# Rotary attention's first part: loads for each head, maxima over four banks at once, one transfer of the maxima, sums on VectorE

## The chip, the cores and the metric

One program runs on the 8 NeuronCores of one Trainium2 chip, each core on its own data. The metric is the device time of the slowest core in microseconds. A core has five engines with a queue each: TensorE (PE in the profile, PEld its weight loads), VectorE (DVE), ScalarE (ACT), GpSimd (POOL), and SyncE (SP), which here issues all transfers. The engines meet only at semaphores.

## The reference, cut to what matters

The model adds eight residual blocks to `x` of 2 x 1024 x 128. The change touches the fifth, an attention of 16 heads with 8 features each and rotary position tables, without a mask:

```python
q = (x @ Wq.T + bq).reshape(b, l, H, HD).transpose(0, 2, 1, 3)
k = (x @ Wk.T + bk).reshape(b, l, H, HD).transpose(0, 2, 1, 3)
v = (x @ Wv.T + bv).reshape(b, l, H, HD).transpose(0, 2, 1, 3)
q = _apply_rope(q, cos, sin)
k = _apply_rope(k, cos, sin)
scores = jnp.einsum('bhsd,bhed->bhse', q, k) * scale
attn = jax.nn.softmax(scores, axis=-1)
out = jnp.einsum('bhse,bhed->bhsd', attn, v)
...
return out @ Wo.T + bo
```

It also touches the semaphores of the two sign-weight linear blocks, which compute `clip((x @ sign(w).T) * scale + bias)`.

## The kernel before

Each core works on one batch of 1024 tokens (`S`), in two groups (`NG`) of 512 (`GW`). The blocks are stages that follow one another: at the end of a stage each engine drains, adds to `stage_done` and waits for the others (`gate`), and SP waits for it before it issues a stage's transfers. The rotary attention is the fifth stage, class `Rope`. Each engine has its program written out by hand.

Its first part goes like this. After the layernorm (lines 184 to 203) TensorE multiplies the normalised input `nT` with four weights of `ra_w` (line 1865: q, q turned by pairs, k, k turned), once six constants have landed. VectorE multiplies the results with the cosine and sine tables (line 2034, `ra_on`), GpSimd adds the two products of q and of k (line 1814). To keep float32 precision in bf16 matmuls, each sum is split into three bf16 parts: ScalarE rounds (line 1988, `ra_pc`), VectorE subtracts what was rounded (line 2041). SP stores the parts in DRAM (`parts`, line 1778) and loads them back, rearranged by heads (line 1786): `ra_qs` and `ra_ks` hold, for a unit `u` of four heads, 72 rows of 9 combinations of parts times 8 features. The loads go in blocks of 24 rows (`b`), eight transfers for each unit, with one semaphore for each unit, because the combinations of `ra_ks` turn by one part from block to block.

Then comes the softmax's maximum. A row piece is 128 queries of a head against 512 keys: one matmul (line 1898) and one maximum on VectorE (line 2055). 32 pieces make one pass `z` (four heads, 512 queries; eight passes). The 16 maxima of a pass are negated, turned by TensorE (line 1905), copied by ScalarE (line 1993, `ra_mt`) and sent by four transfers (line 1801) to row 72 of `ra_qs`, where they meet a row of ones in `ra_ks`, so that the score matmul subtracts them. 44 pieces are computed ahead of the first pass, each with a dummy matmul beside it (`warm`, line 1870), then the loop runs: for each of eight key blocks `j`, two pairs of score matmuls (line 1915), two exponentials on ScalarE (line 2000), eight matmuls with the values (line 1928, as seen by the trace), and four row pieces of the pass ahead, in three PSUM banks that take turns (`RING`).

## Time and profile before

| | us |
|---|---|
| median of three runs | 1134.17 (1133.15 to 1135.43) |
| profiled execution | 1132.36 |
| its span, slowest core (core 5) | 1130.6 |
| spans of the eight cores | 1119.5 to 1130.6 |
| rotary attention, from its first transfer to the end of the stage | 653.5 to about 934 |
| its first row maximum | 699.1 |
| its first score matmul of the loop | 732.7 |

The times of a run include some two microseconds around the span. All rows are of the slowest core. In the trace's answers a row gives the start or the group, the line of the kernel, the operation and its operands (out<-in), and how often it ran; in brackets or behind a bar stands the idle time of the engine before it and what ended it.

### The profile page before, as it was taken

To read this page: it belongs to the slowest core of one execution; us is meant where nothing else is said; L and a number is where in the kernel's file an instruction comes from. 1 tells how busy PE (TensorE), PEld (TensorE's weight loads), DVE (VectorE), ACT (ScalarE), POOL (GpSimd) and SP (SyncE) were. 2 spreads that over 40 slices of the span, in tenths; PEclk is the share of its full clock that TensorE was granted. 3 is DMA by queue.
4 is the path that set the end of the run, shared out by engine and by line. 5 is a ranking of instruction groups with operands and counts; after the bars stand their busy time and mean duration, and the time that the engine had idled before them with its cause. 6 is when DMAs were issued, how large, how long until landed. Compare 5 with 4: busy or idle time off the path is not lost. (4 is left out here: it accounts for less than half of the span.)

```text
span 1130.6 us, 14990 instructions; the slowest of 8 cores (1119.5 to 1130.6 us)
## 1 busy us (share of the span) xinstructions
PE 942.5 (83%) x5785; PEld 476.0 (42%) x5785; DVE 609.8 (54%) x901; ACT 569.7 (50%) x809; POOL 124.6 (11%) x101
## 2 busy tenths in 40 slices
PE   5569777698998677789889677999999985799996
PEld 2336443344444233344444333622222222588885
DVE  1668555566655232556656343888888605434341
ACT  2433116677775324666777321076766762345442
POOL 1136844000000400000000030000000005000000
PEclk9889878999999878899999988999999998799999
DMA  6200014232140001331332027400000002200000
GB/s 220 73 1 1 0 36 119 64 88 72 38 95 20 14 1 35 83 82 33 90 83 50 1 82 128 78 1 1 1 1 1 1 1 85 44 1 1 1 1 8
DMA packets 20889, 48.98 MB, mean 43 GB/s; under 512 B 5465, under 2 KB 12049, under 8 KB 19473
## 3 DMA queue, kind: packets, MB, share of 16 engines
q1 hardware_dynamic: 20818, 48.01, 17.5%
q8 instruction: 47, 0.77, 0.3%
q14 instruction: 24, 0.20, 0.1%
HBM read 21.46 MB, written 1.72 MB: 21 GB/s over the span
## 5 line engine op out<-in xcount | busy, mean ns | idle before, releaser
L2055 DVE TENSOR_REDUCE ra_mx<-ps 128x1 f32<-128x512 f32 x256 | 162.1, 685 | 47.7 <-PE ps L1898 47.7
L2000 ACT ACTIVATE ra_pt<-ps 128x1024 f32<-128x1024 f32 x128 | 123.7, 1022 | 42.9 <-PE ps L1915 42.8
L1898 PE MATMUL ps<-ra_ks,ra_qs 72*128 72x512 bf16 x256 | 90.6, 385 | 9.3 <-DMA ra_ks<-parts 8.4
L1143 DVE TENSOR_TENSOR ab<-ps,rot 128x1024 f32<-128x1024 f32 x32 | 39.2, 1225 | 79.3 <-ACT sq L1051 55.4
L1915 PE MATMUL ps<-ra_qs,ra_ks 73*128 73x512 bf16 x256 | 75.6, 380 | 4.7 <-ACT ra_pt L2000 4.5
L882 PE MATMUL ps<-hA,wl 128*128 128x512 f32 x128 | 64.4, 626 | 7.2 <-DVE nT L203 6.5
L1928 PE MATMUL ps<-ra_pt,ra_vc 128*32 128x512 f32 x512 | 68.2, 605 | 0.6 <-ACT ra_pt L2000 0.6
L1065 ACT ACTIVATE pt<-ps 128x1024 f32<-128x1024 f32 x32 | 32.8, 1024 | 52.1 <-PE ps L905 51.7
L1429 PE MATMUL ps<-cm_qm,cm_kk 128*128 128x32 f32 (+7 forms) x256 | 55.5, 327 | 4.0 <-DVE cm_bm L1658 4.0
L1542 ACT ACTIVATE cm_pt<-ps 128x64 f32<-128x64 f32 (+3 forms) x64 | 26.2, 409 | 62.7 <-PE ps L1437 62.6
L968 PE MATMUL ps<-xcf,wl 128*128 128x512 f32 x96 | 47.7, 639 | 7.0 <-DVE xcf L1190 5.7
L1898 PEld LDWEIGHTS ps<-ra_ks,ra_qs 72*128 72x128 bf16 x256 | 21.0, 97 | 72.3 <-DVE ra_mx L2055 36.0
L1453 PE MATMUL ps<-cm_pt,cm_vc 128*128 128x32 f32 (+7 forms) x256 | 50.5, 325 | 0.0
L892 PE MATMUL ps<-sq,headw 64*64 64x512 f32 x256 | 36.6, 643 | 16.4 <-ACT pt L1065 16.4
L1161 DVE SCALAR_TENSOR_TENSOR qk<-ps,ab 128x1024 f32<-128x1024 f32 x32 | 39.2, 1225 | 20.4 <-ACT ps L1060 17.8
L1151 DVE TENSOR_TENSOR ab<-xw,rot 128x1024 f32<-128x1024 f32 x32 | 39.1, 1223 | 19.3 <-DMA xw<-xs 19.2
L1046 ACT ACTIVATE xs<-ps 128x1024 f32<-128x1024 f32 x32 | 32.8, 1024 | 32.1 <-PE ps L882 32.1
L514 ACT ACTIVATE m_ev<-ps 128x512 f32<-128x512 f32 x32 | 19.1, 597 | 56.2 <-PE ps L400 56.2
L1429 PEld LDWEIGHTS ps<-cm_qm,cm_kk 128*128 128x128 f32 x256 | 42.3, 195 | 11.9 <-issue 8.0
L1870 PE MATMUL ps<-ra_wo,ident 128*128 128x256 f32 (+1 forms) x132 | 46.6, 461 | 0.0
L928 PEld LDWEIGHTS ps<-vs,pt 128*64 128x64 f32 x512 | 34.1, 144 | 27.0 <-issue 27.0
L192 ACT ACTIVATE lns<-ps 128x512 f32<-128x512 f32 (+1 forms) x15 | 8.7, 583 | 72.5 <-PE ps L184 72.5
(267 smaller groups left out, 1842.0 us busy)
## 6 DMA issues: line engine op xcount, KB each, us to landing
xw<-xs SPq DMA_DIRECT2D x128, 128.0 KB, 2.3
vs<-va SPq DMA_DIRECT2D x24, 260.0 KB, 3.2
rot<-in_rot SPq DMA_DIRECT2D x2, 2048.0 KB, 15.8
wl<-in_wl SPq DMA_DIRECT2D x2, 1606.5 KB, 15.7
ra_qs<-parts SPq DMA_DIRECT2D x12, 192.0 KB
vs<-va SPq DMA_DIRECT2D x12, 130.0 KB, 3.5
parts<-ra_pc SPq DMA_DIRECT2D x6, 256.0 KB, 2.3
cm_w<-in_cm_w SPq DMA_DIRECT2D x1, 1536.0 KB, 7.6
```

Source lines behind the costliest of these rows:

```text
L882: mm = pe.matmul(bank[self.PROJ + j], wl[:, self.layer(u), w:w + P], hA[:, self.layer(u), u % NG * GW:(u % NG + 1) * GW], start=True, stop ...
L968: mm = pe.matmul(bank[b + x], wl[:, self.layer(u), w:w + P], xcf[:, :], start=True, stop=True)
L1143: v.tensor_tensor(ab[:, 0, :, :], ps[:, self.PROJ:self.PROJ + 2, :], rotl[l][:, 0, :, g * GW:(g + 1) * GW], ALU.mult).then_inc(self.rot_do ...
L1161: v.scalar_tensor_tensor(qk[:, q:kept + 1:kept - q, :], ps[:, self.NORM:self.NORM + 2, :], 1e12, ab[:, 0, :, :], ALU.min, ALU.mult).then_i ...
L1429: mm = pe.matmul(bank[e % 2][:, c0:c0 + q1 - q0], self.kk[:, n % 2, h, j * P:(j + 1) * P], self.qm[:, n % 2, h, q0:q1], start=h == 0, stop ...
L1453: mm = pe.matmul(bank[4 + u % 2][:, self.head_cols(h, q0 - base, q1 - base)], self.vc[:, n % 2, j, h, :], self.pt[:, e % 3, h * self.qw:h ...
L1870: pe.matmul(bank[6][:, 0:width], ident[:, :], self.wo[:, :, :].rearrange("p u f -> p (u f)")[:, 0:width], start=True, stop=True)
L1898: pe.matmul(bank[b], self.qs[0:self.TERMS, u, h, q0:q0 + P], self.ks[0:self.TERMS, u, h, a * GW:(a + 1) * GW], start=True, stop=True)\
L1915: mm = pe.matmul(bank[h], self.ks[0:self.TERMS + 1, u, h, j * P:(j + 1) * P], self.qs[0:self.TERMS + 1, u, h, half * GW:(half + 1) * GW], ...
L1928: mm = pe.matmul(bank[6][32 * h:32 * h + 32, :], self.vc[:, u, j, h, :], self.pt[:, e % 4, h % 2, :], start=j == 0, stop=j == TB - 1, skip ...
L2000: a.activation(self.pt[:, e % 4, :, :], ps[:, 2 * pair:2 * pair + 2, :], ACT.Exp, scale=float(RD) ** -0.5)\
L2055: v.tensor_reduce(self.mx2[:, z % 2, k:k + 1], bank[self.at("row", r)], AX_X, ALU.max).then_inc(self.max_done, 1)
```

## The change

- Projections wait for `ra_w` alone, VectorE for each half of the table; the table comes in two transfers, the other constants after it, under one semaphore.
- GpSimd's four sums become two of VectorE, each behind the four products of its group.
- Parts 0 and 1 of K are stored twice (`parts` grows from 6 to 8), so that any three parts in turn are one stretch of rows. Loads of `ra_ks` are then one transfer for each block. The first pass gets two transfers and a semaphore for each head; its second half of q, and then units 1 to 3, follow. `ra_qs` is laid out by halves. 38 loads are issued where there were 32.
- The first 40 row pieces go in ten groups of four, in banks 0 to 3 and 4 to 7 by turns, with one maximum over four banks for each group; `count` adapts the semaphore's counts. Four pieces move into the first pass (4 or 5 for each `j`). The maxima are turned after group 8, in bank 7.
- The maxima of a pass go in one transfer of 16 rows.
- Unit loads of a block are three transfers where they were two or three: `LOADS` goes from 8 to 9.
- Both linear stages share five semaphores, which aren't counted up by GpSimd at the start any more; waits lose their `1 +` or get a base.

```diff
-            def __init__(self, name, ln, x, normed, after=None):
+            def __init__(self, name, ln, x, normed, after=None, earlier=None):
...
-                self.loaded, self.signed = sem(name + "_loaded"), sem(name + "_signed")
-                self.ready, self.scaled = sem(name + "_ready"), sem(name + "_scaled")
-                self.clipped = sem(name + "_clipped")
+                self.sems = earlier.sems if earlier else [plain_sem(name + "_" + k) for k in
+                                                          "loaded signed ready scaled clipped".split()]
+                self.loaded, self.signed, self.ready, self.scaled, self.clipped = self.sems
+
+                self.base, self.loads = (earlier.ng, 32) if earlier else (0, 0)
+                self.signs = 2 if earlier else 0
...
-        linear_own = SignLinear("sq", ln_own, xq, nq)
+        linear_own = SignLinear("sq", ln_own, xq, nq, earlier=linear)
...
+            GROUPS = 10
+            FIRST = 4 * GROUPS
+
+            def count(self, r):
+
+                return r + 1 - self.FIRST + self.GROUPS
...
-                for dst, src in ((self.w[:, :, :], "ra_w"), (self.vec[:, :], "ra_vec"), (self.rt[:, :, :], "ra_rt"),
-                                 (self.wo[:, :, :], "ra_wo"), (self.sel[:, :], "ra_sel")):
-                    sp.dma_start(dst, ins[src]).then_inc(self.loaded, 16)
+                sp.dma_start(self.w[:, :, :], ins["ra_w"]).then_inc(self.w_loaded, 16)
+                sp.dma_start(self.vec[:, :], ins["ra_vec"]).then_inc(self.rt_loaded[0], 16)
+                for g in range(NG):
+                    sp.dma_start(self.rt[:, :, g * GW:(g + 1) * GW], ins["ra_rt"][:, :, g * GW:(g + 1) * GW])\
+                        .then_inc(self.rt_loaded[g], 16)
                 sp.dma_start(self.bv[:, :], ins["ra_bv"].partition_broadcast(P)).then_inc(self.loaded, 16)
+                sp.dma_start(self.wo[:, :, :], ins["ra_wo"]).then_inc(self.loaded, 16)
+                sp.dma_start(self.sel[:, :], ins["ra_sel"]).then_inc(self.loaded, 16)
                 sp.dma_start(self.ks[self.TERMS:self.TERMS + 1, :, :, :].rearrange("p u h t -> p (u h t)"), ins["ra_ones"])\
-                    .then_inc(self.ones_loaded, 16)
+                    .then_inc(self.loaded, 16)
+
                 for part in range(self.PARTS):
                     for g in range(NG):
                         sp.wait_ge(self.parts_ready, NG * part + g + 1)
                         sp.dma_start(parts[part:2 * self.PARTS:self.PARTS, :, g * GW:(g + 1) * GW].rearrange("k r t -> r k t"),
                                      self.piece(part, g)).then_inc(self.parts_stored, 16)
-                sp.wait_ge(self.parts_stored, 16 * self.PARTS * NG)
-
-                def load(dst, u, row, first, count, qk):
-
-                    src = bass.AP(parts.tensor, ((qk * self.PARTS + first) * P + 4 * u) * S,
-                                  [[RH * S, count * RD], [S, 4], [1, S]])
-                    sp.dma_start(dst[row:row + count * RD, u, :, :], src).then_inc(self.unit_loaded[u], 16)
-
-                for u in range(self.NU):
+                        if part < self.PARTS - 1:
+                            sp.dma_start(parts[2 * self.PARTS + part, :, g * GW:(g + 1) * GW], self.piece(part, g)[:, 1, :])\
+                                .then_inc(self.parts_stored, 16)
+                sp.wait_ge(self.parts_stored, 16 * self.PARTS * NG + 16 * (self.PARTS - 1) * NG)
+
+                def source(part, head, t0, *dims):
+
+                    return bass.AP(parts.tensor, (part * P + head) * S + t0, [list(d) for d in dims])
+
+                block_rows = self.PARTS * RD
+                for h in range(4):
+                    sp.dma_start(self.ks[0:self.TERMS, 0, h, :],
+                                 source(self.PARTS, h, 0, (P * S, self.PARTS), (RH * S, block_rows), (1, S)))\
+                        .then_inc(self.head_loaded[h], 16)
+                    sp.dma_start(self.qs[0:self.TERMS, 0, 0, h, :],
+                                 source(0, h, 0, (0, self.PARTS), (RH * S, block_rows), (1, GW)))\
+                        .then_inc(self.head_loaded[h], 16)
+                for b in range(self.PARTS):
+                    sp.dma_start(self.qs[b * block_rows:(b + 1) * block_rows, 0, 1, :, :],
+                                 source(0, 0, GW, (RH * S, block_rows), (S, 4), (1, GW))).then_inc(self.half_loaded, 16)
+                for u in range(1, self.NU):
                     for b in range(self.PARTS):
-
-                        row = b * self.PARTS * RD
-                        load(self.qs, u, row, 0, self.PARTS, 0)
-                        load(self.ks, u, row, b, self.PARTS - b, 1)
-                        if b > 0:
-                            load(self.ks, u, row + (self.PARTS - b) * RD, 0, b, 1)
+                        rows = slice(b * block_rows, (b + 1) * block_rows)
+                        for half in range(GB):
+                            sp.dma_start(self.qs[rows, u, half, :, :],
+                                         source(0, 4 * u, half * GW, (RH * S, block_rows), (S, 4), (1, GW)))\
+                                .then_inc(self.unit_loaded[u], 16)
+                        sp.dma_start(self.ks[rows, u, :, :],
+                                     source(self.PARTS + b, 4 * u, 0, (RH * S, block_rows), (S, 4), (1, S)))\
+                            .then_inc(self.unit_loaded[u], 16)
                 for z in range(self.NZ):
                     u, half = divmod(z, GB)
 
                     sp.wait_ge(self.mt_ready, z + 1)
-                    for h in range(4):
-                        sp.dma_start(self.qs[self.TERMS:self.TERMS + 1, u, h, half * GW:(half + 1) * GW]
-                                     .rearrange("p (i t) -> p i t", t=P), self.mt[4 * h:4 * h + 4, z % 2, :])\
-                            .then_inc(self.maxima_loaded, 16)
-
-            LOADS = 3 + 5
+                    sp.dma_start(self.qs[self.TERMS:self.TERMS + 1, u, half, :, :].rearrange("p h (i t) -> p (h i) t", t=P),
+                                 self.mt[:, z % 2, :]).then_inc(self.maxima_loaded, 16)
...
-                for g in range(NG):
-                    for qk in range(2):
-                        p.wait_ge(self.ab_done, 4 * g + 2 * qk + 2)
-                        p.tensor_tensor(self.f[:, g, qk, :], self.ab[:, 2 * qk, g, :], self.ab[:, 2 * qk + 1, g, :], ALU.add)\
-                            .then_inc(self.added, 1)
...
             def at(self, *piece):
+                if piece == ("turn", 0):
+                    return 7
                 return self.RING[self.place[piece] % 3]
...
             def rows_before(self, z, j):
 
+                if z == 0:
+                    return self.FIRST + 4 * j + (j + 1) // 2
                 return min(self.ROWS * self.NZ, self.ROWS * (z + 1) + 4 * (j + self.AHEAD))
...
-                pe.wait_ge(self.loaded, 96)
+                pe.wait_ge(self.w_loaded, 16)
...
-                warm(18, GW)
+                pe.wait_ge(self.loaded, 64)
+                warm(6, 14, GW)
...
+                def first_rows(n):
+                    z, k, h, i, _ = self.row_piece(4 * n)
+                    if z == 0 and i == 0:
+                        pe.wait_ge(self.head_loaded[h], 32)
+                    if z == 1:
+                        pe.wait_ge(self.half_loaded, 16 * self.PARTS)
+                        if n == self.GROUPS - 1:
+                            pe.wait_ge(self.mt_ready, 1)
+                    need(pe, self.max_done, n - 1)
+                    if 1 <= n < 8:
+                        warm(4 * (n % 2), 1, GW)
+                    for j in range(4):
+                        _, _, h, i, a = self.row_piece(4 * n + j)
+                        mm = pe.matmul(bank[4 * (n % 2) + j], self.qs[0:self.TERMS, 0, z, h, i * P:(i + 1) * P],
+                                       self.ks[0:self.TERMS, 0, h, a * GW:(a + 1) * GW], start=True, stop=True)
+                    mm.then_inc(self.row_ready, 1)
                 def turn_maxima(z):
-                    b = take("turn", z)
+                    b = take("turn", z) if z else self.at("turn", 0)
...
-                for r in range(self.rows_before(0, 0)):
-                    row(r)
-                    warm(1, GW // 2)
-                    if r == self.ROWS + 3:
+                for n in range(self.GROUPS):
+                    first_rows(n)
+                    if n == self.GROUPS - 2:
                         turn_maxima(0)
-                warm(4, GW)
+                pe.wait_ge(self.max_done, self.GROUPS - 1)
+                warm(0, 1, GW)
                 pe.wait_ge(self.preset, 2)
-                pe.wait_ge(self.ones_loaded, 16)
                 for z in range(self.NZ):
                     for j in range(TB):
                         k0, k1 = self.rows_before(z, j), self.rows_before(z, j + 1)
-                        scores(z, j, 0, range(k0, min(k0 + 1, k1)))
-                        scores(z, j, 1, range(k0 + 1, min(k0 + 2, k1)))
+                        if (z, j) == (0, 0):
+                            k0 -= 2
+                            scores(z, j, 0, ())
+                            scores(z, j, 1, ())
+                        else:
+                            scores(z, j, 0, range(k0, min(k0 + 1, k1)))
+                            scores(z, j, 1, range(k0 + 1, min(k0 + 2, k1)))
...
-                v.wait_ge(self.loaded, 96)
                 for g in range(NG):
+                    v.wait_ge(self.rt_loaded[g], 32 if g == 0 else 16)
                     for j in range(4):
                         v.wait_ge(self.proj_ready, 4 * g + j + 1)
                         v.scalar_tensor_tensor(self.ab[:, j, g, :], bank[4 * g + j], self.vec[:, j:j + 1],
                                                self.rt[:, j % 2, g * GW:(g + 1) * GW], ALU.add, ALU.mult).then_inc(self.ab_done, 1)
+                    v.wait_ge(self.ab_done, 4 * (g + 1))
+                    v.tensor_tensor(self.f[:, g, :, :], self.ab[:, 0:4:2, g, :], self.ab[:, 1:4:2, g, :], ALU.add)\
+                        .then_inc(self.added, 1)
...
-                for r in range(self.rows_before(0, 0)):
-                    row(r)
-                    if r == self.ROWS - 1:
+                for n in range(self.GROUPS):
+                    z, k, _, _, _ = self.row_piece(4 * n)
+                    v.wait_ge(self.row_ready, n + 1)
+                    v.tensor_reduce(self.mx2[:, z, k:k + 4], ps[:, 4 * (n % 2):4 * (n % 2) + 4, :], AX_X, ALU.max)\
+                        .then_inc(self.max_done, 1)
+                    if n == 7:
                         maxima(0)
```

## Rows read from the trace of the kernel before

**Rows 1.** The page: busy time of the engines, and the last chain by engine.

```profile
PE 942.5 (83%) x5785; PEld 476.0 (42%) x5785; DVE 609.8 (54%) x901; ACT 569.7 (50%) x809; POOL 124.6 (11%) x101
...
PE 35%; DVE 5%; ACT 3%; DMA 2%; issue 2%; SPq 1%; POOLq 0%; POOL 0%; DVEq 0%; ACTq 0%
```

**Rows 2.** Chain in order of time, rotary stage (start, duration, what).

```profile
656.16 6.58 DMA ra_bv<-in_ra_bv
680.39 1.06 ACT ra_pc L1988
681.47 2.27 DMA parts<-ra_pc
686.88 11.45 DMA ra_ks<-parts
729.04 3.87 PE ps L1870 x10
```

**Rows 3.** Timeline, projections (start, duration, engine, line, operation).

```profile
653.47 0.33 SPq L1771 DMA_DIRECT2D ra_w<-in_ra_w  x1
653.50 1.98 PE L184 MATMUL ps<-xT,centrew 128*128 128x512 f32 x4 [1.60 <-DVEq L153]
655.38 1.98 PE L187 MATMUL ps<-lns,meanw 128*128 128x512 f32 x4
657.99 0.69 DVE L203 TENSOR_TENSOR nT<-ps,lns 128x512 f32<-128x512 f32 x1 [4.57 <-ACT lns L198]
664.96 0.75 DVE L2034 SCALAR_TENSOR_TENSOR ra_on<-ps,ra_vec,ra_rd 128x512 f32<-128x512 f32 x1 [5.12 <-PE ps L1865]
676.78 3.57 DVE L2041 TENSOR_TENSOR ra_pt<-ra_pt,ra_pc 128x1024 f32<-128x1024 f32 x3 [2.25 <-ACT ra_pc L1988]
```

**Rows 4.** DMA issues: count, KB each, median us to landing, of the page.

```profile
ra_w<-in_ra_w SPq DMA_DIRECT2D x1, 320.0 KB, 5.0
ra_vec<-in_ra_vec SPq DMA_DIRECT2D x1, 2.5 KB, 5.2
```

**Rows 5.** Windows: busy of PE, PEld, DVE, ACT, POOL; granted clock; DMA share; GB/s.

```profile
657.40:662.78 5.38, 0.00 (x0) 0.00 (x0) 1.38 (x2) 1.69 (x3) 0.00 (x0) 0.87 0.80 300
662.78:668.00 5.22, 5.22 (x6) 2.18 (x7) 1.50 (x2) 0.00 (x0) 0.56 (x1) 0.50 0.00 0
698.47:702.40 3.93, 3.93 (x10) 2.52 (x11) 2.07 (x3) 0.00 (x0) 0.00 (x0) 0.50 0.72 96
```

**Rows 6.** Windows while the parts are loaded (columns as in rows 5).

```profile
683.76:684.80 1.04, 1.04 (x4) 0.42 (x3) 0.00 (x0) 0.00 (x0) 0.00 (x0) 1.00 0.00 0
684.80:687.00 2.20, 2.20 (x7) 1.00 (x6) 0.00 (x0) 0.00 (x0) 0.00 (x0) 1.00 0.94 182
687.00:726.00 39.00, 30.60 (x126) 20.69 (x125) 25.25 (x41) 0.27 (x1) 0.00 (x0) 0.87 0.75 109
723.00:726.00 3.00, 3.00 (x15) 1.99 (x14) 2.99 (x6) 0.27 (x1) 0.00 (x0) 1.00 0.47 98
```

**Rows 7.** Timeline of VectorE and SP ahead of the loop.

```profile
699.09 0.69 DVE L2055 TENSOR_REDUCE ra_mx<-ps 128x1 f32<-128x512 f32 x1 [17.15 <-PE ps L1898]
702.75 18.95 DVE L2055 TENSOR_REDUCE ra_mx<-ps 128x1 f32<-128x512 f32 x29 [0.40 <-PE ps L1898]
721.73 0.19 DVE L2059 TENSOR_REDUCE ra_mx<-ra_mx 128x16 f32<-128x32 f32 x1
722.03 7.74 DVE L2055 TENSOR_REDUCE ra_mx<-ps 128x1 f32<-128x512 f32 x12
724.49 52.59 SPq L1801 DMA_DIRECT2D ra_qs<-ra_mt  x12
```

**Rows 8.** Chain in the loop's first pass (as rows 2).

```profile
739.03 0.99 PE ps L1928 x8
741.65 0.22 PE ps L1898
741.87 0.99 PE ps L1928 x8
```

## What the change should do to the time

> **What bounds the kernel now.** I read the page first: TensorE is busy 83% of the span and carries 35% of the chain that ended last, so no engine off that chain pays by itself [rows 1]. Then I looked only at the stage that the diff touches, the rotary attention, in the chain in order of time. Its prefix is a line of waits: a constant load until 662.74, the projections, GpSimd's sums, casts and subtractions, the last store of the parts, and an 11.45 us wait for a load of `ra_ks`; at 729.04 ten dummy matmuls follow and then, from 732.9, the score loop [rows 2]. So this stage is bound by transfers until 698.47, then by VectorE, which reduces one row in about 0.65 us (18.95 / 29) until 729.77 [rows 7], and from 732.9 by TensorE, 2.84 us per step of j [rows 8]. Everything behind the stage waits for it at a gate, so what the start of the loop gains or loses reaches the end.
>
> The profiled execution took 1132.36 us (span 1130.6); the median of the runs shown is 1134.17, 1.81 more. I add changes in us to both.
>
> **Part 1: projections, sums, stores.** The PE now waits only for `ra_w`, issued at 653.47 and landed after 5.0 us [rows 3, 4], that is 658.5; the normalised input is ready at 657.99 + 0.69 = 658.68 [rows 3]. So projections start at 658.8, not 662.78. TensorE has then idled only since 655.38 + 1.98 = 657.36; after 1.60 us of idling it ran its next four pieces in 1.98 us, after 5.42 us it ran six in 5.22 us at 1.2 GHz [rows 3, 5]. I take 2.4 GHz: 0.86 us per result (two pieces of 0.43). Its results come at about 659.9, 660.8, 661.6 and 662.5; the first half of the table should be in by then (everything before it on the queue is in at 659, and all six constants were in by 662.74 [rows 2], so it costs 2 us at most). VectorE's product is 0.75 us, and its new sum of 128x1024 I price as its subtraction, 1.22 us [rows 3]. Group 0 is summed at 664.6, group 1 (four products from there) at 668.9. The four subtractions follow at 3.57 / 3 = 1.19 us each, the casts (about 1.06 us) beside them except the last, which ends at 674.95. Before it ended at 681.46 [rows 2]. The sum on VectorE stands ahead of group 1's products in its queue, which costs 1.2 us there, but they would have waited for TensorE anyway until 663.4. GpSimd is left with its memsets. Gain 6.5 us; if the clock stays low, 3.4 less, so 3 to 6.9. Store and first issue follow as before (2.27 us), so the loads start to be issued at 677.3 instead of 683.76. The other constants, due before the dummy matmuls near 669 and the additions of the value bias near 674, were all in by 662.74 [rows 2], and nothing waits for them. The four added stores of K go out between the others, at one issue of about 0.4 us each, and have landed before the last one.
>
> **Part 2: the loads.** Bytes are the same: 72 rows x 4 heads x 1024 bf16 are 576 KB for each unit of q, and as much of k, so 4608 KB for four units; after, 4 x (144 + 72) + 3 x 96 for the first and 1152 for each of the others is the same. What changes is the order: head 0 needs two transfers, not eight. Before, the traffic began about 1.1 us after the first issue (none until 684.80) and lasted to about 728.2; from 687 to 726 it moved 109 GB/s at 0.75 of the engines' time, and still 98 at 0.47 [rows 6]. So the rate does not follow the number of busy engines, and 4.72 MB need 43.3 us.
> A share of 0.72 to 0.75 is 12 of 16 engines, which is how 24 rows split evenly; 16 would not divide them. The head loads are led by a count of 3 (three parts), so in the same way I take three engines for them; the bound is twelve. Three engines move at most 3/16 of (300 / 0.80) = 70 GB/s, by the window of the constant loads [rows 5]. Head 0 (221 kB) then takes 3.1 us and has landed by 682; the first row is reduced near 683, not 699.09: 16 us earlier.
>
> The Trainium skill, "DMA: Bandwidth & Descriptors", section "Why a DMA increments its semaphore by 16 and not by 1", says that a transfer runs on the largest number of engines up to 16 that divides the outermost counts of both its sides. The trace agrees for 24 rows (0.75); by it the head loads get three engines, a rule that speaks against this change. By twelve engines my sum below would be 5 us shorter, by three it is as it stands.
>
> **Part 3: the maxima.** A reduction of four banks costs 0.19 us (the one of 32 elements) plus 2016 / 480 of the 0.50 us that 512 elements take more, 2.29 us, against four times 0.65 = 2.6; these are the bounds [rows 7]. Eight of them, 18.3 us, make the first 32 maxima; before it was 721.73 - 699.09 = 22.6. If nothing stalls they end at 701.5, the maxima are turned and ready for transfer 1.3 us later, and the last two groups and the dummy matmul end near 706. With heads arriving late (8.2 us each while twelve engines share 109 GB/s) the fourth lands at 707 and this ends near 712. One transfer saves three issues of some 0.4 us.
>
> **What is late next.** The maxima's transfer is issued behind all 38 loads on SP's queue. Small transfers do not overtake: `ra_vec`, 2.5 KB, took 5.2 us behind `ra_w` [rows 4]. Before, it was issued at 724.49 [rows 7], when the loads were almost through, and ten dummy matmuls covered the rest until 732.9. Now it waits for the loads, and this sets the loop's start. Its 16 rows touch the busiest engines too.
> When do the loads end? Traffic starts at 678.4. Until 682.1 (eight issues of 0.33 to 0.5 us with their gaps, plus 1.1) only three engines work, 23 GB/s each: 85 kB of the 614 kB that each of these three has in all. Then twelve share 109 GB/s, 9.1 each; the other nine finish their 319 kB at 717.2, and the three still have 210 kB each, 9.1 us at 23 GB/s: 726.4. With about 0.5 us to land, the scores start at 727.0 instead of 732.9, where the dummy matmuls end [rows 2] (its first weights 0.5 us earlier, so I count from 732.4): 5.4 us gained of the 16. Bounds: 722.2 if the heads use twelve engines at the same rate; 740.7 if the three stay at 9.1 GB/s to the end.
>
> **Part 4: after the start.** Before, TensorE came to the loop warm. Now it idles 15 us or more ahead of it, and when it had waited for the loads it ran 3.9 us, 698.47 to 702.40, at 1.2 GHz [rows 5]; half of that is lost, plus the new order of the first step (both scores, then five rows): 2.4 us, bounds 0 to 3.4. Forty rows are done ahead instead of 44, so 4 more rows lie in the first pass: four matmuls of 0.22 us, 0.9 in all [rows 8], or four reductions of 0.65, 2.6; I take 1.5, since steps with five rows are VectorE's and those with four TensorE's. The later passes have the same rows and order as before, and their units' loads are in by then.
> The shared semaphores of the two linear stages take five small POOL instructions from the load stage; that hides below the first constants, which TensorE waits for there, and counts nothing.
>
> **Sum:** -5.4 + 2.4 + 1.5 = -1.5 us: 1130.9 for the profiled execution, 1132.7 for the median.
>
> **Rivals.**
> *Loads drain faster.* While only loads of 24 rows had begun, 684.80 to 687, they moved 182 GB/s [rows 6]; the loads of 16 and 8 rows vanish. Half way, at 146, the nine engines end at 708.3 and the three at 717.4, the scores start at 717.9: -14.5 + 3.9 = -10.6, so 1124; with twelve engines for the heads 710.7 and 1117. Against it: later stretches hold 24-row loads too and move 98 to 109. A page bears on this: the Trainium skill's "SBUF — State Buffer", section "Door 1: The DMA port swizzle", says that the rate follows how many of the SBUF ports the partitions reach, which would favour this case; this trace can't tell ports from another limit.
> *The maxima overtake the loads*, on an engine that is free: scores at 705 to 714, 1111 to 1120. Against it stands `ra_vec`.
> *Slower: three engines carry the heads and never catch up.* Each has 614 kB against 319; if their pieces of 1 and 2 KB go slowly, or they stay at 9.1 GB/s to the end, the last load lands at 735 to 740.7, the scores start 2.6 to 8.3 us later than before, and with 3.9 us on top the kernel takes 1141 to 1146. It decides from a start of the scores at 732.4 - 3.9 = 728.5; beyond 730.8 it can be measured.
> *The prefix doesn't get earlier* because projections still run at 1.2 GHz: 3.4 us on everything, 1136.
>
> **How the numbers follow.** About 0.2% (2.3 us) is what a measurement of this kernel can tell from no change. Forecast 0.58, with own range 1128 to 1138: 0.22 faster, 0.27 the same, 0.09 slower. Faster drain 0.15 and overtaking 0.03: faster. Three engines too slow 0.17: slower. Cold projections 0.07: 0.05 the same, 0.02 slower. Sums: faster 0.40, same 0.32, slower 0.28. The range 1120 to 1144 leaves out overtaking, the best of the faster drain and the worst of the slower one.
>
> **What would show it.** Right: first projection near 658.8 after the same start; last part stored by 677; first reduction near 683 and of about 2.29 us; then a hole on TensorE before the first score, released by a transfer of `ra_mt`; loads busy past 720 with a share falling to 3/16 at the end. Wrong: scores that start within 3 us of the maxima's transfer, head loads with a share of 0.75, or a drain that ends before 715 or after 733.

## The result: 0.8% slower, outside the range

The changed kernel took 1147.33 us, median of 12 runs (1135.51 to 1156.86), beside 1134.10 us for the kernel before, also of 12. The ratio is 1.0076, 95% interval [1.0041, 1.0112]. The forecast was 1132.7, a gain of 1.5 us, with a range of 1120 to 1144. By the ratio the change costs 8.6 us (1134.1 x 0.0076), less than the medians differ by: 1142.7, near the end of the range.

Medians, here and below, are over all runs of a kernel; some runs are disturbed by something that slows the kernel before in the same way, and the ratios leave those out, so the ratios are what to judge by.

The page of the changed kernel (as [rows 1]; PEclk is the granted clock of TensorE in tenths, in 40 slices of the span):

```profile
span 1146.8 us, 14764 instructions; the slowest of 8 cores (1119.5 to 1146.8 us)
...
PE 950.8 (83%) x5697; PEld 460.3 (40%) x5697; DVE 608.5 (53%) x873; ACT 571.2 (50%) x809; POOL 119.5 (10%) x97
...
PEclk8899877899999988999999998558999999799999
```

The record holds 88 matmul pieces fewer than before, yet TensorE is busy 8.3 us longer [rows 1], and in the middle of the span two slices of 28.7 us have a granted clock of about a half. That is where to look. The chain in order of time, core 1 (start, duration, what; as [rows 2, 8]):

```profile
659.64 3.69 PE ps L1890 x8
...
675.07 2.16 DMA parts<-ra_pc
677.25 0.82 SPq L1809
...
709.58 1.04 SPq L1825
710.67 15.00 DMA ra_qs<-ra_mt
725.81 1.86 PE ps L1960 x4
...
743.86 1.87 PE ps L1973 x8
745.73 0.97 PE ps L1926 x2
746.70 0.85 PE ps L1960 x2
747.98 0.85 PE ps L1960 x2
749.26 1.87 PE ps L1973 x8
...
787.36 1.00 PE ps L1973 x8
```

The first part became shorter: the loads are issued from 677.25 and the scores start at 725.81. But a step of the loop then takes 749.26 - 743.86 = 5.40 us, where it took 2.84 [rows 8]; eight matmuls with the values take 1.87 us instead of 0.99, until 787.36, where they take 1.00 again. The windows of core 1 show the same (busy time of PE, PEld, DVE, ACT, POOL; granted clock; DMA share; GB/s):

```profile
678.00:683.00 5.00, 3.23 (x8) 1.14 (x6) 0.00 (x0) 0.00 (x0) 0.00 (x0) 1.00 0.14 34
...
708.00:722.00 14.00, 1.62 (x2) 0.07 (x1) 2.19 (x1) 0.00 (x0) 0.00 (x0) 0.62 0.60 97
...
725.80:785.00 59.20, 59.19 (x173) 13.84 (x174) 30.66 (x48) 23.19 (x24) 0.00 (x0) 0.50 0.00 1
788.00:900.00 112.00, 108.34 (x589) 31.95 (x589) 94.12 (x159) 77.82 (x91) 0.00 (x0) 1.00 0.00 1
```

TensorE is idle for the maxima's transfer, falls to 1.2 GHz in that time, and then works 59.2 us without a pause at 1.2 GHz. On the other seven cores the clock had fallen before: there the last two dummy pieces ahead of this wait already took 1.93 to 2.08 us, against 1.02 to 1.13 for a pair at 2.4 GHz, behind waits of 1.5 to 2 us among the last groups of rows; the long wait kept it down. One of them, core 3:

```profile
704.67 2.07 PE L1895 MATMUL ps<-ra_wo,ident 128*128 128x512 f32 x2 [0.54 <-DVE ra_mx L2130]
```

A timeline of core 1 (start, duration, engine, line; in brackets the idle time before and what ended it):

```profile
654.29 0.34 SPq L1782 DMA_DIRECT2D ra_w<-in_ra_w  x1
...
659.64 7.11 PE L1890 MATMUL ps<-nT,ra_w 128*128 128x512 f32 x16 [1.47 <-DVE nT L203]
...
684.27 1.02 PE L1943 MATMUL ps<-ra_ks,ra_qs 72*128 72x512 bf16 x4 [3.04 <-DMA ra_qs<-parts]
...
685.33 2.29 DVE L2130 TENSOR_REDUCE ra_mx<-ps 128x4 f32<-128x2048 f32 x1 [9.79 <-PE ps L1943]
...
704.93 0.19 DVE L2115 TENSOR_REDUCE ra_mx<-ra_mx 128x16 f32<-128x32 f32 x1
...
725.81 1.86 PE L1960 MATMUL ps<-ra_qs,ra_ks 73*128 73x512 bf16 x4 [16.19 <-DMA ra_qs<-ra_mt]
...
953.40 1.13 PE L1988 MATMUL ps<-ra_on,ra_wo 128*128 128x512 f32 x2 [2.07 <-DVE ra_on L2124]
```

and the two rows that answer to the last two in the kernel before, core 5:

```profile
732.75 0.60 PE L1915 MATMUL ps<-ra_qs,ra_ks 73*128 73x512 bf16 x2
...
932.39 1.12 PE L1943 MATMUL ps<-ra_on,ra_wo 128*128 128x512 f32 x2 [2.08 <-DVE ra_on L2068]
```

These two rows give the measure used from here on: the loop, from the start of its first scores to the start of the last output matmuls, took 199.64 us before and 227.59 us after. The span grew by 16.2 us: 6.94 won up to the loop, 27.95 lost in it, and 4.8 less in the stages behind it. This is one execution, of 1148.61 us; its 16.2 us stand beside 8.6 by the ratio.

Read in the same way on each of the eight cores of a profiled execution, the loop tells the kernels apart (the experiments are below):

| kernel | first scores at, 8 cores | length of the loop, 8 cores |
|---|---|---|
| before | 725.8 to 734.4 | 199.6 on all |
| changed | 717.7 to 736.1 | 205.8 to 227.6 |
| dummies over the wait (e1) | 717.7 to 726.8 | 201.7 on all |
| transfer first (e2) | 704.8 to 713.4 | 201.7 to 211.2 |
| heads by 24 rows (e3) | 710.7 to 715.9 | 207.6 to 227.6 |
| before, first part only (e4) | 722.0 to 735.9 | 199.6 on all |
| before, without dummies (e5) | 724.2 to 731.0 | 203.2 to 227.4 |
| transfer first, heads by 24 (e6) | 699.5 to 714.9 | 202.5 to 213.0 |
| transfer first, dummies (e7) | 709.8 to 717.1 | 201.7 on all |
| all three (e8) | 703.4 to 708.7 | 201.7 on all |
| all three, short tail (e9) | 702.0 to 708.7 | 201.7 on all |
| dummies behind the wait (e10) | 727.5 to 734.2 | 201.7 on all |

### The profile page after: what moved, and what is told of

It is laid out like the page before. It is cut to its first block and busy times, and to the rows that moved or that the text cites. A ratio compares the mean times of both kernels' runs of the same rounds, so it can differ in the third digit from the quotient of the medians.

```text
span 1146.8 us, 14764 instructions; the slowest of 8 cores (1119.5 to 1146.8 us)
## 1 busy us (share of the span) xinstructions
PE 950.8 (83%) x5697; PEld 460.3 (40%) x5697; DVE 608.5 (53%) x873; ACT 571.2 (50%) x809; POOL 119.5 (10%) x97
## 5 line engine op out<-in xcount | busy, mean ns | idle before, releaser
L2108 DVE TENSOR_REDUCE ra_mx<-ps 128x1 f32<-128x512 f32 x216 | 137.4, 685 | 65.4 <-PE ps L1926 65.4
L1960 PE MATMUL ps<-ra_qs,ra_ks 73*128 73x512 bf16 x256 | 85.5, 423 | 20.4 <-DMA ra_qs<-ra_mt 16.2
L1926 PE MATMUL ps<-ra_ks,ra_qs 72*128 72x512 bf16 x216 | 84.7, 435 | 0.9 <-DVE ra_mx L2108 0.9
L1973 PE MATMUL ps<-ra_pt,ra_vc 128*32 128x512 f32 x512 | 76.9, 676 | 0.6 <-ACT ra_pt L2049 0.6
L882 PE MATMUL ps<-hA,wl 128*128 128x512 f32 x128 | 67.0, 648 | 7.1 <-DVE nT L203 6.4
L1960 PEld LDWEIGHTS ps<-ra_qs,ra_ks 73*128 73x128 bf16 x256 | 25.0, 106 | 66.1 <-issue 34.2
L1926 PEld LDWEIGHTS ps<-ra_ks,ra_qs 72*128 72x128 bf16 x216 | 18.6, 104 | 74.6 <-issue 36.4
L1058 ACT ACTIVATE ps<-ps,cols 128x1024 f32<-128x1024 f32 x32 | 34.9, 1089 | 15.6 <-PE ps L892 15.6
```

The source lines that it names most:

```text
L882: mm = pe.matmul(bank[self.PROJ + j], wl[:, self.layer(u), w:w + P], hA[:, self.layer(u), u % NG * GW:(u % NG + 1) * GW], start=True, stop ...
L1926: pe.matmul(bank[b], self.qs[0:self.TERMS, u, half, h, i * P:(i + 1) * P], self.ks[0:self.TERMS, u, h, a * GW:(a + 1) * GW], start=True, s ...
L1960: mm = pe.matmul(bank[h], self.ks[0:self.TERMS + 1, u, h, j * P:(j + 1) * P], self.qs[0:self.TERMS + 1, u, half, h, :], start=True, stop=True)
L1973: mm = pe.matmul(bank[6][32 * h:32 * h + 32, :], self.vc[:, u, j, h, :], self.pt[:, e % 4, h % 2, :], start=j == 0, stop=j == TB - 1, skip ...
L2108: v.tensor_reduce(self.mx2[:, z % 2, k:k + 1], bank[self.at("row", r)], AX_X, ALU.max).then_inc(self.max_done, 1)
```

## The experiments

**e1: cover the wait.** Theory C says that the idle wait costs the loop its clock; the rival L says that the loop is slow because of what is in it.

```diff
                 pe.wait_ge(self.max_done, self.GROUPS - 1)
-                warm(0, 1, GW)
+                warm(0, 18, GW)
                 pe.wait_ge(self.preset, 2)
```

> The changed kernel with 18 dummy fp32 matmuls instead of one ahead of the wait for the maxima's transfer; nothing else differs. Theory C (clock): the loop of the changed kernel is slow because TensorE idles some 16 us for the transfer, falls to 1.2 GHz, and the loop then runs at 1.2 GHz for tens of us. The 18 dummies are 18 x 0.86 = 15.5 us at 2.4 GHz and fill that wait: the scores start at about 726 as in the changed kernel, the granted clock shows no stretch at half after 710, a step of the first pass takes about 2.84 us, and the time is 1124 to 1131. Theory L (loop): the loop is slow because of what is in it (rows in the new order and banks, q in its new layout, the loads of units 1 to 3 landing beside it): the clock stretch may go, but steps stay above 4 us and the time stays at 1140 to 1150.

Core 1, timeline:

```profile
709.10 17.88 PE L1895 MATMUL ps<-ra_wo,ident 128*128 128x512 f32 x36
726.82 1.03 PE L1960 MATMUL ps<-ra_qs,ra_ks 73*128 73x512 bf16 x4
...
928.52 1.96 PE L1988 MATMUL ps<-ra_on,ra_wo 128*128 128x512 f32 x2 [2.08 <-DVE ra_on L2124]
```

and one of its windows:

```profile
726.80:785.00 58.20, 56.15 (x305) 16.25 (x304) 49.83 (x83) 39.47 (x44) 0.00 (x0) 1.00 0.00 1
```

The scores start when they did (726.82), at 2.4 GHz, and in the same 58 us 305 matmuls run where the changed kernel ran 173. The loop takes 201.7 us on all eight cores. Some cores were at half clock after 710, until 714 at the latest, which the expectation had not; but it was over before any loop began. So the same loop with the same loads is as fast as forecast once TensorE comes to it warm; L falls. The ratio is 0.9968 [0.9924, 1.0012], against 1.0076 for the changed kernel. That is -3.6 us (0.0032 x 1134.1) from the kernel before, which the interval does not tell from no change; the median of 1134.49 is above the 1124 to 1131 expected, though the kernel before had 1140.49 in this series.

**e2: the transfer ahead of loads that aren't urgent.**

```diff
+                def transfer(z):
+                    ...
                 for u in range(1, self.NU):
+                    if u == 2:
+                        transfer(0)
                     for b in range(self.PARTS):
 ...
-                for z in range(self.NZ):
+                for z in range(1, self.NZ):
```

> The changed kernel with the first transfer of the maxima issued ahead of the 18 loads of units 2 and 3 instead of behind them; nothing else differs. Theory Q (queue): the transfer waits for the loads issued ahead of it. Now it is issued when the maxima are there, at about 706, with only old loads in the queues; it lands some 3 us later, the scores start at 709 to 712 instead of 725.8, TensorE idles too briefly to lose its clock, and the time is 1108 to 1120. Theory C alone, without Q: the transfer is slow by itself (15 us from issue to landing), scores start at 720 or later and the half-clock stretch stays, 1135 to 1150. A rival to both: the 18 loads now fall into the loop and hold it up (unit 2's rows), so that what is won at the start is lost in the second or third pass: 1125 to 1140.

Core 3, timeline:

```profile
701.09 1.12 PE L1899 MATMUL ps<-ra_wo,ident 128*128 128x512 f32 x2 [1.79 <-DMA ra_qs<-parts]
...
709.86 0.58 SPq L1821 DMA_DIRECT2D ra_qs<-ra_mt  x1
...
713.37 1.91 PE L1964 MATMUL ps<-ra_qs,ra_ks 73*128 73x512 bf16 x4
```

and two windows:

```profile
713.40:734.00 20.60, 20.60 (x60) 5.02 (x59) 11.30 (x18) 8.08 (x8) 0.00 (x0) 0.51 0.54 102
737.00:780.00 43.00, 41.52 (x228) 11.73 (x225) 36.98 (x63) 29.47 (x34) 0.00 (x0) 1.00 0.01 1
```

The scores start 3.5 us after the transfer is issued and don't wait for it: it is not slow by itself, it stood in the queue. The 18 loads of units 2 and 3 land beside the loop (0.54 of the DMA engines' time) and don't hold it up: on core 6, where TensorE came to it warm, it takes the same 201.7 us as in e1. The ratio is 0.9891 [0.9823, 0.996], median 1124.95, short of the 1108 to 1120 expected: TensorE had lost its clock behind the shorter waits among its last rows (1.79 us of idling at 701.09 is one), and five of eight loops still began with some 20 us at 1.2 GHz and took 210.4 to 211.2 us. Theory Q holds, and C as well.

**e3: heads in transfers of 24 rows.**

```diff
-                    sp.dma_start(self.ks[0:self.TERMS, 0, h, :], ...)
-                    sp.dma_start(self.qs[0:self.TERMS, 0, 0, h, :], ...)
+                    for b in range(self.PARTS):
+                        rows = slice(b * block_rows, (b + 1) * block_rows)
+                        sp.dma_start(self.ks[rows, 0, h, :], source(self.PARTS + b, h, 0, (RH * S, block_rows), (1, S)))...
+                        sp.dma_start(self.qs[rows, 0, 0, h, :], source(0, h, 0, (RH * S, block_rows), (1, GW)))...
 ...
-                        pe.wait_ge(self.head_loaded[h], 32)
+                        pe.wait_ge(self.head_loaded[h], 32 * self.PARTS)
```

> The changed kernel with each head of unit 0 loaded by six transfers of 24 rows instead of two of 72 rows; order, queue and dummies as changed. Theory E (the 72-row transfers of the heads occupy 3 of 16 engines, as their rows divide, and hold the queue back): the first rows start at 681 to 683 instead of 684.3, the last load is issued before 703 instead of at 709.6, the maxima's transfer lands at 712 to 718 instead of 725.8, and the time falls by the 8 to 12 us that the loop starts sooner, less or more what the clock does: 1125 to 1142. If the drain of the 38 loads is set by something else (HBM reads, the other cores), 16 more issues of 0.4 to 0.7 us each on SP make it later: scores at 726 to 732, 1145 to 1155.

Core 4, timeline:

```profile
683.72 17.80 DVE L2130 TENSOR_REDUCE ra_mx<-ps 128x4 f32<-128x2048 f32 x8 [6.59 <-PE ps L1943]
...
700.56 0.37 SPq L1825 DMA_DIRECT2D ra_ks<-parts  x1
702.61 0.59 SPq L1832 DMA_DIRECT2D ra_qs<-ra_mt  x1
...
714.33 1.86 PE L1960 MATMUL ps<-ra_qs,ra_ks 73*128 73x512 bf16 x4 [8.05 <-DMA ra_qs<-ra_mt]
```

The eight reductions run back to back, SP is through with its 54 loads before the maxima are there, and the scores start at 710.7 to 715.9 on the eight cores, where the expectation had the transfer land at 712 to 718. The transfer still stands behind loads for 714.33 - 702.61 = 11.7 us, TensorE idles 8 us and the loops take 207.6 to 227.6 us: what the loads win, the clock takes in part. Ratio 0.9951 [0.9899, 1.0003], median 1134.56: better than the changed kernel's 1.0076, but no difference from the kernel before that can be told.

**e4: the first part of the change alone, on the kernel before.** `w_loaded`, `rt_loaded` and the table's halves as in the diff, the two sums on VectorE instead of GpSimd's four, and the shared semaphores of the linear stages, which free the ones that it needs:

```diff
-                pe.wait_ge(self.loaded, 96)
+                pe.wait_ge(self.w_loaded, 16)
 ...
+                    v.wait_ge(self.rt_loaded[g], 32 if g == 0 else 16)
 ...
+                    v.tensor_tensor(self.f[:, g, :, :], self.ab[:, 0:4:2, g, :], self.ab[:, 1:4:2, g, :], ALU.add)\
+                        .then_inc(self.added, 1)
```

> The kernel before with only the first part of the change: the projections wait for their weights alone, the rotary table is loaded in halves with semaphores of their own, and VectorE makes the sums that GpSimd made. The loads of the heads, the rows, the maxima and the loop are those of before. The prediction's first part: the loads are issued 6.5 us sooner, everything up to the loop moves by that, and the time is 1126 to 1129. Rival: the loads are issued sooner but wait for something else or the loop begins in a lower clock, 1133 to 1140.

Core 5, timeline:

```profile
663.55 0.33 SPq L1774 DMA_DIRECT2D ra_w<-in_ra_w  x1
...
687.30 0.31 SPq L1795 DMA_DIRECT2D ra_qs<-parts  x1
...
735.90 0.60 PE L1920 MATMUL ps<-ra_qs,ra_ks 73*128 73x512 bf16 x2
```

This core entered the stage 10 us later than the one of [rows 3]; so count from its first transfer. To the first load it is 687.30 - 663.55 = 23.75 us, before 683.76 - 653.47 = 30.29 [rows 3, 6]: 6.54 us won, forecast 6.5. On the eight cores it is 22.9 to 24.9 us, before 27.1 to 30.3. From there to the scores it is 48.6 us, before 49.0. Median 1128.79, ratio 0.9919 [0.9872, 0.9966]. The loop stays at 199.6 us: here the old dummies stand ahead of it.

**e5: the kernel before without its dummies.** The converse of e1.

```diff
                     row(r)
-                    warm(1, GW // 2)
 ...
-                warm(4, GW)
                 pe.wait_ge(self.preset, 2)
```

> The kernel before without the dummy matmuls of its first rows and without the four ahead of its loop; nothing else differs. Theory C: TensorE comes into the loop at 1.2 GHz and stays there for tens of us although the loop keeps it busy: steps of 5 us and more, 1142 to 1160. The forecast's own view (a cold start costs 2 to 3 us and the loop warms itself at once): 1130 to 1137. Theory L: the loop of the kernel before has none of the new order and layout, so it stays at 2.84 us per step, 1130 to 1137.

Core 4, windows:

```profile
697.00:731.00 34.00, 25.77 (x45) 4.57 (x46) 26.84 (x46) 0.27 (x1) 0.00 (x0) 0.50 0.67 93
731.10:790.00 58.90, 58.90 (x171) 14.00 (x171) 29.64 (x46) 23.28 (x24) 0.00 (x0) 0.50 0.00 1
```

Here TensorE is at half clock from its first rows on, behind the wait for the loads. In the old loop, with the old rows and layout, it then runs 58.9 us busy at 1.2 GHz too. The loops take 203.2 to 227.4 us; median 1152.68, ratio 1.0084 [1.0029, 1.0138]. The 48 dummies, pure extra work, were worth 0.8% to the kernel before.

**e6: e2 and e3 together.**

> Both at once: heads in 24-row transfers, and the first transfer of the maxima ahead of the loads of units 2 and 3. With the heads landing sooner no group of first rows waits for its head after the first: the reductions run back to back from about 683 to 703, the scores start at 705 to 708 on every core (705 to 713 in the kernel that only moved the transfer). By theory C the time still depends on whether the clock stays up through the first rows: 1108 to 1122 with a half-clock stretch of some 25 us at the loop's start, under 1105 without one. By theory E's rival (the drain is not set by the heads' engines) scores start at 705 to 713 as with the transfer alone: 1118 to 1130.

From a core's first rows to its scores it is 23.0 to 23.4 us on all eight cores, where the changed kernel's core 1 needed 725.81 - 684.27 = 41.5. The scores were at 699.5 to 714.9, not within 3 us as expected, because the cores enter the stage at different times. Seven cores show at most 10 us at half clock around the start of the loop; core 4 shows what is left of the trouble:

```profile
699.60:725.00 25.40, 25.40 (x74) 6.00 (x73) 13.28 (x21) 10.13 (x10) 0.00 (x0) 0.50 0.40 79
```

Median 1125.05, above the 1108 to 1122 expected, ratio 0.9895 [0.9837, 0.9953] from three runs: that the scores come sooner than in e2 (0.9891) can't be told in the time.

**e7 and e8: with dummies in the waits**, on e2 and on e6. `EXTRA` is 3 in e7 and 2 in e8:

```diff
+                    need(pe, self.max_done, n - 1)
+                    if n >= 1:
+                        warm(4 * (n % 2), EXTRA if z == 0 and i == 0 else 1, GW)
                     if z == 0 and i == 0:
                         pe.wait_ge(self.head_loaded[h], ...)
 ...
-                    need(pe, self.max_done, n - 1)
-                    if 1 <= n < 8:
-                        warm(4 * (n % 2), 1, GW)
 ...
-                warm(0, 1, GW)
+                warm(0, 5, GW)
```

> The transfer of the maxima ahead of units 2 and 3, and dummy matmuls where TensorE waits: three instead of one ahead of each later head, one ahead of the two last groups, five instead of one ahead of the loop. Theory C: the stretch at half clock at 701 to 731 goes or shrinks, the loop starts at 706 to 714 and runs at 2.84 us a step from its start: 1103 to 1115, some 12 us below the kernel that only moved the transfer (a loop of 24 us at half clock does about half the work). If the clock of these stretches is not what costs, the dummies cost their own 1 to 5 us: 1122 to 1130.

e7: no core is at half clock from 700 to the end of the loop, and each loop takes 201.7 us. The time did not fall as expected: ratio 0.9875 [0.9834, 0.9916], from two runs, can't be told from 0.9891 without the dummies. A reason stands in the table: the scores now start at 709.8 to 717.1, some 5 us later, since the dummies cost their own time, and up to 9.5 us are won in the loop.

> All three: heads in 24-row transfers, the maxima's transfer ahead of units 2 and 3, and the dummies (two ahead of each later head). If theories Q, C and E all hold: scores at 704 to 709 on every core, no stretch at half clock after 700, 1100 to 1110, the fastest of all. If the heads' transfers are not what holds the first rows back, as with the dummies and the transfer alone, 1103 to 1115.

e8: scores at 703.4 to 708.7 and no stretch at half clock, as expected, 201.7 us for each loop. Median 1112.92, above the 1100 to 1110 expected, ratio 0.9818 [0.9788, 0.9847].

**e9: as e8 with two dummies ahead of the loop.**

```diff
-                warm(0, 5, GW)
+                warm(0, 2, GW)
```

> The version with heads in 24-row transfers, the early transfer and the dummies, with two dummies instead of five ahead of the loop. There the scores start 6.0 us after the issue of the maxima's transfer on every core, without idle time, since five dummies and the last four rows come between; with one dummy they started 3.4 us after the issue. If the wait is short enough that the clock holds, the scores start 2 to 2.6 us sooner on every core and the loop keeps its 201.7 us: 0.2% faster, ratio 0.979 to 0.981. If those dummies are what keeps the clock up, some cores show 10 to 25 us at half clock from about 702, their loops last 206 to 212 us, and the ratio is 0.985 to 0.99.

Core 3, timeline:

```profile
705.25 0.59 SPq L1821 DMA_DIRECT2D ra_qs<-ra_mt  x1
...
708.71 1.03 PE L1964 MATMUL ps<-ra_qs,ra_ks 73*128 73x512 bf16 x4
...
910.42 1.13 PE L1992 MATMUL ps<-ra_on,ra_wo 128*128 128x512 f32 x2 [2.07 <-DVE ra_on L2128]
```

and its windows ahead of the scores and behind:

```profile
690.00:708.00 18.00, 15.34 (x49) 5.97 (x48) 16.39 (x10) 0.27 (x1) 0.00 (x0) 1.00 0.41 92
708.70:785.00 76.30, 73.87 (x402) 21.63 (x400) 65.73 (x111) 51.58 (x58) 0.00 (x0) 1.00 0.15 29
```

The scores start 3.46 us after the issue, against 6.03 in e8, the clock stays up on all eight cores, and the loop keeps its 201.7 us. Median 1110.90, ratio 0.9776 [0.975, 0.9802]: 2.2% below the kernel before and the lowest of all, though its interval still touches that of e8.

**e10: dummies behind the wait.** Left open so far: why a TensorE that is always busy doesn't get its clock back.

```diff
                 warm(0, 1, GW)
+                pe.wait_ge(self.maxima_loaded, 16)
+                warm(0, 8, GW)
                 pe.wait_ge(self.preset, 2)
```

> The changed kernel, in which TensorE idles for the transfer as it did, with eight dummy fp32 matmuls behind that wait, directly ahead of the scores; they take 8 x 0.86 = 6.9 us at 2.4 GHz, 13.8 at 1.2, and are pure delay for the scores. Theory M (it is the loop's own mix of matmuls, 128x32 weights and 73-row scores, that keeps TensorE at 1.2 GHz although it is always busy there; dense 128-row matmuls bring the clock back within about 5 us, as in the projections of the kernel before): the dummies run cold for some 4 to 6 us, then at 2.4 GHz, the scores start 9 to 11 us after the transfer lands, the loop takes 201.7 us on every core and the time is 1130 to 1140, below the changed kernel in spite of the delay. Theory T (the clock stays low for a time of its own, whatever runs): the dummies take 13.8 us, the loops remain 4 to 20 us too long, and the time is 1150 to 1165.

Core 0, timeline:

```profile
725.12 9.26 PE L1895 MATMUL ps<-ra_wo,ident 128*128 128x512 f32 x16 [15.06 <-DMA ra_qs<-ra_mt]
734.22 1.03 PE L1960 MATMUL ps<-ra_qs,ra_ks 73*128 73x512 bf16 x4
...
935.93 1.12 PE L1988 MATMUL ps<-ra_on,ra_wo 128*128 128x512 f32 x2 [2.07 <-DVE ra_on L2126]
```

After 15 us of idling the sixteen pieces take 9.26 us, 2.4 more than 16 x 0.43: five or six pieces of 0.86 ran cold, and then the clock was back. On the eight cores the sixteen pieces take 8.71 to 9.86 us, and the granted clock rises 3.2 to 5.5 us after the first of them. The loop takes 201.7 us on all eight cores. So theory T falls. Theory M holds as far as the trace goes: this work brings the clock back within 6 us, where the changed kernel's loop had needed 10 to 59. What in the loop's work makes the difference no run separates. In time the runs are less plain: median 1143.59, ratio 1.003 [0.997, 1.0089], where 1130 to 1140 was expected, and not to be told from the changed kernel's 1.0076; whether TensorE recovered in every run as it did in the profiled one is open.

## Why the prediction was wrong

**Part 1** (6.5 us from projections, sums and stores) was right: e4 measured 6.54. In the changed kernel the first projection came at 659.64 for a stage entered 0.8 us later, and its sixteen pieces ran at 0.44 us each, so at 2.4 GHz as taken.

**Part 2** was right in what sets it, and late by some 2 us: the head loads left most of the DMA engines idle (share 0.14 from 678 to 683, and 0.19 from 682 to 684), the first reduction came at 685.33, not near 683, and with transfers of 24 rows (e3) the last load was issued 21.8 us after the first instead of 32.3. That share agrees with what the prediction cited from the Trainium skill, "DMA: Bandwidth & Descriptors", section "Why a DMA increments its semaphore by 16 and not by 1": 3 of 16 engines would be 0.19 once all three are busy. What the Trainium skill's other page cited there, "SBUF — State Buffer", section "Door 1: The DMA port swizzle", says of ports no run here shows.

**Part 3** was right in price: a maximum over four banks takes 2.29 us. The 32 maxima were there at 704.93, between the 701.5 and the 712 of the text.

**What is late next** was right, and e2 shows the mechanism: the maxima's transfer waits behind the loads. The scores started at 725.81 on the slowest core, forecast 727.0. The end of the loads looked as described, seen in the DMA view of core 1 from 677 to 727 (40 slices, busy share in tenths, then GB/s):

```profile
DMA  0111111265467969695985976967968722121000
GB/s 0 3 25 59 62 74 77 87 190 128 122 166 106 153 106 185 109 195 83 145 98 90 170 85 125 117 75 121 134 119 151 118 64 58 52 61 37 22 7 0
```

From about 717 on the share is 0.1 to 0.2: few engines are left with work. The traffic ended near 725 rather than 726.4.

**Part 4** is the step that failed: "it ran 3.9 us, 698.47 to 702.40, at 1.2 GHz ...; half of that is lost, plus the new order of the first step ...: 2.4 us, bounds 0 to 3.4". On the slowest core of the profiled execution the loop lost 227.6 - 201.7 = 25.9 us to the clock, and on the best one 4.1. The idle time was foreseen and so was the cold start; the recovery was carried over from a stretch with other work in it. Between 698.47 and 702.40 the kernel before ran rows with a dummy beside each, and the dummies went on until the loop [rows 2, 5]; in the loop there are none. e5 shows that the row does not carry over even within the kernel before: without the dummies the same wait ends in a loop at half clock. e1 and e10 show that dummies cure it, ahead of the wait's end or behind it. The row behind the estimate had dummies in it, and no row of a loop that starts cold stood behind the bounds.
The other term of this part, four more rows in the first pass, was taken at 1.5 us; with the new order of the first step, which no run separates from it, it measured 201.7 - 199.6 = 2.1, inside its bounds of 0.9 to 2.6.

**The sum with the measured terms**: 725.8 instead of 727.0 for the scores, 25.9 instead of 2.4 for the clock and 2.1 instead of 1.5 for the rows give -1.5 - 1.2 + 23.5 + 0.6 = +21.4 us for the slowest core; its span grew by 16.2. Of the rest, 4.8 us are what the stages behind took less on this core, and 0.4 comes from the forecast's count from 732.4, where the scores before started at 732.75.

**The rivals.** The slower one named a time close to what came, 1141 to 1146, but for another reason. Since the cores enter the stage at different times, count from the first load to the scores: forecast 727.0 - 677.3 = 49.7 us, 51.2 or more for that rival, 40.6 or less for the faster drain. The eight cores took 43.6 to 53.0; the slowest core 48.6, and only core 2 (53.0) was on the rival's side, with a span of 1140.7, not the longest. No core drained as fast as the faster drain wanted, and nothing overtook. A prefix that gains nothing is excluded by e4. No rival had the clock of the loop as its cause.

**Open** is why the loops get their clock back after such different times: in the profiled execution of the changed kernel 10 to 27 us after the first scores on seven cores and 59 on core 1, with the same program.

## What to carry to other kernels

Before taking away idle work in front of a loop, or putting a wait there, ask whether the loop itself can bring TensorE's clock back; how fast it recovered elsewhere is only evidence for the work that ran there. A small transfer that a chain waits for belongs ahead of large ones that are needed later: here moving one transfer took the ratio from 1.0076 to 0.9891, and with faster heads and dummies in the waits it came to 0.9776. Compare the loop's length core by core: a number that is the same on all eight cores (199.6, 201.7) and one that scatters (205.8 to 227.6) tell a changed amount of work from a changed clock.

## What the runs showed of the hardware that was not expected

A TensorE that is busy without a pause can stay at 1.2 GHz: 59.19 of 59.20 us in the changed kernel, 58.90 of 58.90 in e5; eight fp32 matmuls of 128x512 with full weights, put in front of the same loop, brought it to 2.4 GHz within 3.2 to 5.5 us on eight of eight cores (e10). And SP took longer to issue the same transfers behind the head loads of 72 rows than behind those of 24: on core 1 the nine loads of line 1825 took 0.43 us each in e3 and 0.43 to 1.34 in the changed kernel, although e3 issues 16 transfers more ahead of them. That the head loads hold the issue up would explain it; no run shows that step by itself.
